# A front of an SSM and attention kernel: rows of a product moved to GpSimd, centring moved to VectorE, a sum moved into TensorE

## What was changed

The five rows 0, 1, 3, 5 and 6 are multiplied on GpSimd; rows 2, 4 and 7 stay on VectorE and read their magnitude from PSUM. The magnitudes of rows 0 and 1 are made before the sines. The two halves of a left table are no longer added: the result has twice the matmuls with tables, which sum in PSUM. The mean is no longer taken off by matmuls in each chunk: one matmul makes a table of negated means, ScalarE copies it, and VectorE adds it while it moves the result to `hx` (before, ScalarE copied it). The negated steps are made on GpSimd. The scaling of `qsc` comes before the weights on VectorE. The stores and loads of h are issued after the last chunk, with two weight chunks between them. The fills, matmuls whose result nobody reads, have other counts.

```diff
+POOL_ROWS = (0, 1, 3, 5, 6)
+PICK_BANKS = (0, 0, 0, 0, 1, 0, 1, 0)
+LATE_PAIRS = {2: 0, 3: 1, 4: 0, 5: 1, 6: 1, 7: 0}
-WARM = (12, 8, 6, 3, 3, 3, 2, 6)
+WARM = (12, 11, 3, 3, 3, 2, 1, 3)
...
 # SyncE
-            for k in range(NCHK):
-                sp.wait_ge(h_read, k + 1)
+            sp.wait_ge(h_read, NCHK)
+            for k in range(NCHK):
                 rows = h_dram[k * CS:(k + 1) * CS].rearrange("(g s) ca p -> (s ca) g p", s=S4)
                 sp.dma_start(rows, hx[:, k].rearrange("q (g p) -> q g p", p=NP)).then_inc(kept.h_out[k], 16)
-                if k >= 2:
-                    load(k - 2)
+            for i in range(NRAW, NRAW + EARLY_SPLITS):
+                sp.wait_ge(kept.pool_lo, i - NRAW + 1)
+                sp.dma_start(raw[:, i % NRAW, :], ins["stream"][i]).then_inc(kept.raw_in[i % NRAW], 16)
+            for k in range(NCHK):
                 sp.wait_ge(kept.h_out[k], 16)
...
 # VectorE
+            def row(k):
+                dve.wait_ge(job_read, mag_job(k) + 1)
+                v.tensor_tensor(waves[:, k], mag_of(k), waves[:, k], ALU.mult).then_inc(row_dve, 1)
+            def centred(k):
+                dve.wait_ge(chunk_done, k + 1)
+                means = neg_means[:, k * CG:(k + 1) * CG].unsqueeze(2).broadcast_to([P, CG, NP])
+                v.tensor_tensor(hx[:, k].rearrange("q (g p) -> q g p", p=NP),
+                                result_ps[k % 2][:, 0:CG * NP].rearrange("q (g p) -> q g p", p=NP), means,
+                                ALU.add).then_inc(h_read, 1)
+            left(0, 0); left(1, 0); left(0, 1); left(1, 1)
+            centred(0); row(2); centred(1); x_low(0)
+            left(0, 2); left(1, 2); centred(2); row(4); x_low(1); centred(3)
+            left(0, 3); left(1, 3); centred(4); x_low(2); row(7); centred(5); x_low(3)
+            centred(6); x_low(4); centred(7); x_low(5); x_low(6); x_low(7)
...
 # GpSimd
+            g.tensor_scalar(minus[:], steps[:, 0:STEP_COLS], -1.0, None, ALU.mult).then_inc(minus_ready, 1)
...
-                g.tensor_tensor(lt[:, 0, part(j)], lt[:, 0, part(j)], lt[:, 1, part(j)], ALU.add).then_inc(lt_ready, 1)
             pool.wait_ge(total_ready, 1)
+            for k in POOL_ROWS:
+                pool.wait_ge(job_read, max(mag_job(k), ROW_JOB + k) + 1)
+                g.tensor_tensor(waves[:, k], mag_of(k), waves[:, k], ALU.mult).then_inc(row_pool, 1)
...
 # TensorE
-                for s4 in range(S4):
-                    ca = slice(s4 * CA, (s4 + 1) * CA)
-                    mm(res_ps[k % 2][ca, 0:CG * NP], total_by[:, s4].rearrange("q c a -> q (c a)"), group,
-                       start=True, stop=False)
                 for gl in range(CG):
-                    for s4 in range(S4):
-                        sl = gl * S4 + s4
-                        last = mm(res_ps[k % 2][s4 * CA:(s4 + 1) * CA, gl * NP:(gl + 1) * NP],
-                                  lt[:, 0, k * CS + sl, :], waves[:, k, sl * NP:(sl + 1) * NP],
-                                  start=False, stop=(gl == CG - 1))
+                    for i in range(2):
+                        for s4 in range(S4):
+                            sl = gl * S4 + s4
+                            last = mm(result_ps[k % 2][s4 * CA:(s4 + 1) * CA, gl * NP:(gl + 1) * NP],
+                                      lt[:, i, k * CS + sl, :], waves[:, k, sl * NP:(sl + 1) * NP],
+                                      start=i == 0, stop=i == 1)
...
+            spread_means(); result(0); result(1); row_rates(4); row_rates(5)
+            pick(0); result(2); pick(1); result(3); row_rates(6); pick(2); result(4)
+            row_rates(7); pick(3); result(5); pick(4); result(6); pick(5); result(7); pick(6)
             pick(NCHK - 1)
```

## What the kernel has to compute

```python
dtA = A * dt[:, None]
Cc = Bc[None, :, :] * Cc
Cc = Cc * (jnp.exp(dtA) - 1.0) / A
V = jnp.exp(dtA[:, :, None] * ell)                    # ell = 0 .. 1023
K = 2.0 * jnp.einsum('chn,hnl->chl', Cc, V).real      # h: 16 x 128 x 1024
...
h = _L0_tok_ref(...)
h = h + _L0_attn_ref(_layernorm(h), ...)
h = h + _L0_ffn_ref(_layernorm(h), ...)
```

## Where the time went without the edit

| | before |
|---|---|
| median of 3 runs | 361.4 us |
| profiled execution, slowest core | 362.11 us |
| its span in the profile | 360.3 us |
| PE / DVE / ACT / POOL busy | 339.8 / 250.9 / 212.8 / 77.4 us |
| left products start (DVE) | 27.91 us |
| first result matmul (PE) | 42.21 us |
| last low part of x ends (DVE) | 63.40 us |
| first value matmul (PE) | 63.70 us |
| first granted clocks: 0 to 10, 10 to 20, 20 to 25 us | 1.00, 0.55, 0.87 |

### One profiled run, no edit

The page is one execution under the profiler, slowest core; times in us unless marked ns, Lnnn a source line. Parts: engine busy times, 40 slices in busy tenths (PEclk is TensorE's granted clock), DMA queues, the critical chain, the costliest instruction groups (busy, mean ns, idle before and its releaser), DMA issues.

```text
span 360.3 us, 6473 instructions; the slowest of 8 cores (357.0 to 360.3 us)
## 1 busy us (share of the span) xinstructions
PE 339.8 (94%) x2522; PEld 297.0 (82%) x2522; DVE 250.9 (70%) x398; ACT 212.8 (59%) x409; POOL 77.4 (21%) x92
## 2 busy tenths in 40 slices
PE   5799397999989999999999999999999999999996
PEld 5654166888989889989989989989988998787984
DVE  4858966756768837837856874893883786878923
ACT  2668166554677828827845763872872875676510
POOL 0662905000224104203301401310510321000000
PEclk9689689999999999999999999999999999999999
DMA  7941035497443663573472464354356342573303
GB/s 160 289 128 32 2 73 116 110 300 282 172 138 120 165 227 118 174 235 103 138 246 100 144 203 181 118 180 171 118 178 231 117 166 72 178 251 94 118 0 116
DMA packets 20526, 54.64 MB, mean 152 GB/s; under 512 B 6288, under 2 KB 7696, under 8 KB 20368
## 3 DMA queue, kind: packets, MB, share of 16 engines
q1 hardware_dynamic: 20496, 54.23, 47.9%
HBM read 51.08 MB, written 2.10 MB: 148 GB/s over the span
## 4 chain that ended last, share of the span: by engine, by line
PE 87%; DVE 8%; DMA 2%; ACT 1%; issue 1%; SPq 0%; DVEq 0%; POOL 0%
PE acc L887 13%; PE acc L889 13%; PE acc L888 13%; PE proj L887 11%; PE proj L889 11%; PE proj L888 11%; PE score L1004 4%; DVE lt L433 3%; DVE waves L456 3%; PE turn L1013 2%; DMA freqs<-in_freqs 2%; PE pair L704 1%; PE turn L887 1%; PE res L716 1%; PE turn L888 1%; PE turn L889 1%
## 5 line engine op out<-in xcount | busy, mean ns | idle before, releaser
L1243 DVE TENSOR_TENSOR wl<-raw,wh 128x1024 fp32r<-128x1024 f32 x90 | 108.1, 1220 | 14.9 <-ACT wh L1088 14.4
L1088 ACT ACTIVATE wh<-raw 128x1024 fp32r<-128x1024 f32 x90 | 93.2, 1055 | 25.4 <-PE acc L889 14.8
L887 PE MATMUL proj<-xh,wh 128*128 128x256 f32 x336 | 96.2, 286 | 0.0
L889 PE MATMUL proj<-xh,wl 128*128 128x256 f32 x336 | 93.8, 279 | 0.0
L888 PE MATMUL proj<-xl,wh 128*128 128x256 f32 x336 | 93.8, 279 | 0.0
L888 PEld LDWEIGHTS proj<-xl,wh 128*128 128x128 f32 x336 | 63.3, 188 | 0.4
L887 PEld LDWEIGHTS proj<-xh,wh 128*128 128x128 f32 x336 | 63.2, 188 | 0.4
L889 PEld LDWEIGHTS proj<-xh,wl 128*128 128x128 f32 x336 | 63.2, 188 | 0.0
L1147 ACT ACTIVATE prob<-prob,stat 128x128 f32<-128x128 f32 x64 | 25.0, 391 | 54.0 <-DVE stat L1331 54.0
L887 PE MATMUL acc<-wh,oh 128*128 128x512 f32 x128 | 50.4, 394 | 0.0
L888 PE MATMUL acc<-wl,oh 128*128 128x512 f32 x128 | 50.0, 390 | 0.0
(11 more groups left out here) (205 smaller groups left out, 494.7 us busy)
## 6 DMA issues: line engine op xcount, KB each, us to landing
raw<-in_stream SPq DMA_DIRECT2D x92, 512.0 KB, 4.6
qsc<-qsc SPq DMA_DIRECT2D x4, 256.0 KB, 4.0
h_rows<-hx SPq DMA_DIRECT2D x8, 128.0 KB, 2.2
h<-h_rows SPq DMA_DIRECT2D x8, 128.0 KB, 3.6
out<-h SPq DMA_DIRECT2D x3, 256.0 KB, 2.0
bias<-in_bias SPq DMA_DIRECT2D x1, 512.0 KB, 5.4
steps<-in_steps SPq DMA_DIRECT2D x1, 384.0 KB, 6.8
out<-h SPq DMA_DIRECT2D x2, 128.0 KB, 1.9
```

What stands on the lines that cost most here:

```text
L887: mm(out, wah, bh, start=start, stop=False)
L889: return mm(out, wal, bh, start=False, stop=stop)
L1088: nc.scalar.activation(dst, src, ACT.Copy).then_inc(done, 1)
L1243: v.tensor_tensor(dst, src, hi.bitcast(F32), ALU.subtract).then_inc(done, 1)
```

## Forecast, written ahead of the run

The prediction took VectorE's ordered list of work, not TensorE, to bound the front. From 361.4 us, less 9.7 for earlier values, plus 2.5 for half clock, it forecast about 354.2 us, range 350.5 to 357.8.

## Timing with the edit

Faster: a run takes 0.71% less time than it did.

The changed kernel takes 359.59 us against 361.62 us for the kernel before (medians, 6 executions each): a ratio of 0.9929, 95% interval 0.9909 to 0.9948. So it is faster, by 0.7% or 2.0 to 2.6 us, where 2.0% had been forecast.

The account below looks back on a forecast made before the run.

Parts of the forecast that it names:

- What bounds the front: Up to the first value matmul: VectorE's ordered work, not TensorE, sets the time; the change starts the values 9.7 us earlier.
- The first part: Start of the front (magnitudes early, longer fill, negated steps on GpSimd): comes out within 1.5 us of before.
- The clock: TensorE in the front: more table matmuls bring five to six microseconds at half clock, giving back about 2.5 us.
- The count of matmuls: TensorE in the front: multiplying by two tables means 32 matmuls more for each chunk.
- h in time: Behind the front: h, moved in one burst, ready perhaps 11 us after the values start, its statistics wanted at about 17 us.
- The way to a slower time: Behind the front: burst and two weight chunks delay h and later weights, values and projections stall, near 364 us; slower 0.04.
- The end: Behind the front: TensorE sets the time, so the gain made in the front should last.

## Looking back

### Why the prediction was right in its direction and wrong in its size

The main cause of the measured outcome: the new front makes the values (the value matmuls of the attention, the first readers of the front's result) start some 11 us earlier, but the stores and loads of h, moved in one burst behind the front, bring h back so late that on the slowest core TensorE stands 6.3 us and then works 5.9 us on what takes 3.2 us at full clock. With h moved as before, and all else as changed, the kernel takes 352.6 us instead of 359.6 us; with the new movement of h put alone into the kernel before, that one takes 370.9 us instead of 361.2 us.

- What bounds the front. Forecast: VectorE's ordered list, stretched by GpSimd's additions; with rows on GpSimd and magnitudes in PSUM 19.4 us of work and 6.5 us of waits, the values 9.7 us earlier. Right: from the first left product to the last low part of x it took 26.7 us (25.00 to 51.66), with 1.22 us for a row, 0.42 us for a centring, and 2.39 us for a row of GpSimd's, beside VectorE. (Before, only the three rows beside GpSimd's work took more than 1.22 us; with their 2.3 to 3.4 us they made the mean of 1.78.) From the first left product to the first value matmul the eight cores took 36.4 us in the mean before and 26.7 us changed, 9.7 us less.
- The first part. Forecast: within 1.5 us of before. So it was in the mean of the cores (first left product at 25.66 before, 24.40 changed). On the two slowest cores it came out 2.9 us earlier (27.91 and 25.00 us), as the one of before was late. Its six fills (matmuls whose result nobody reads) between the turns of the two tables began at 17.25 us and, with a clock of 0.50 in 15 to 20 us, took 2.93 us; on another core of the same execution, at 1.00, they began at 14.85 us and took 1.66 us, and the first left product came at 23.71 us. The changed kernel has three fills there, 0.97 us.
- The clock. Forecast: five to six microseconds at half clock in the front, 2.5 us lost, read from 0.50 in 40 to 45 us before, where TensorE was busy 2.65 of 5 us. Its price was too high. The slowest core had 1.00 from 20 to 75 us. On three of the eight cores the clock did fall (0.50 to 0.78 in 40 to 45 us); they took 27.1 us from the first left product to the first value matmul, the other five 26.5 us. What decides between them is not shown. The count of matmuls was off as well: 32 more in each chunk, but the 8 that took the mean off are gone, so 24 more.
- h in time. Forecast: ready 11 us after the values start, wanted at 17 us, so no cost. This is the step that failed. h was complete 20.9 us after the values' start on the slowest core (15.4 us on the best), against 3.9 us before. The statistics, one weight split and the deviations behind it take 5.3 us, so it was wanted 14.6 us after. The term that decides is the 11 us, for which the forecast named no row: had it held, h would have been in time for 14.6 us as well. The transfers had been idle (4 GB/s) for 19 us of the front, and then moved 3.17 MB in mostly small packets at 137 GB/s, two weight chunks ahead of the loads. With these two chunks issued behind the loads, h came 14.6 us after the values and the kernel took 354.5 us.
- The price of that. Between first value and first projection matmul the kernel before took 22.8 us and the changed one 32.0 us. Of the 9.2 us, 6.3 us are standing and 2.7 us the lowered clock: the spreading of the deviations and the last value chunk took 5.9 us where the kernel before needs 3.2 us.
- The way to a slower time. Forecast: the burst eats the whole gain, about 364 us. It was the right mechanism, held for unlikely; it ate 9.2 of 12.2 us.
- The end. Behind the first projection matmul TensorE sets the time: 273.5 us to the end before, as changed, and with h moved as before (273.4). What reaches that mark is kept to the end, as forecast.

So on the slowest cores of the profiled executions: 12.2 us gained ahead of the values, 9.2 us lost behind them, 3.0 us left. The forecast had 9.7 gained, 2.5 lost to the clock and nothing to h.

### What to carry to other kernels

When a stage is shortened, every transfer that used to hide behind it has less time: compute for each the moment at which its last byte is wanted, from the reader backwards, and cost the transfer by what the same small packets took in a trace under a like load, not by their bytes (one load of h took 3.6 us spread out and 9.3 us in the burst). A transfer moved from between the work to its end loses the idle time of the queue, and what is issued in order behind it is late too, so undoing one of the waits may only expose the next. And on eight cores a burst near its limit is paid for by the core that fares worst.

### What the runs showed of the hardware that was not expected

- The same burst took 15.4 to 20.9 us from the values' start to h complete on eight cores of one execution, though their values started within 1.5 us of each other. The slowest core changes from one execution to the next. What orders them was not tried.
- In one execution of the changed kernel two cores did the same before 40 us (TensorE busy 3.13 and 3.34 of 5 us on core 1, 3.12 and 3.34 on core 7, from 30 to 40 us), and in 40 to 45 us core 1 had a granted clock of 0.50 and core 7 of 1.00. So the clock in this front differs from core to core, and the work in these windows doesn't tell why.
- The small transfers spread over the front are perhaps not quite free. From the first left product to the first value matmul the mean of the cores was 26.7 to 26.8 us in three profiled executions with all stores behind the last block, and 27.1, 27.8 and 27.9 us in three with a store behind each block. Whether the transfers cause it was not isolated.
